# Weighting gathered rows on ScalarE, one activation per column and head, instead of one DVE product

### Which function is being tuned?

```python
def f(y):
    return jax.ops.segment_sum(y[src3] * e3, dst3, num_segments=N)
k1 = f(x)
k2 = f(x + dt * k1 / 3)
k3 = f(x + dt * (k2 - k1 / 3))
k4 = f(x + dt * (k1 - k2 + k3))
y = x + dt * 0.125 * (k1 + 3 * (k2 + k3) + k4)
```

### Which lines change?

In every hop ScalarE now waits for a block's gathers and multiplies them by the weights, with one activation for each of 8 columns and 4 heads: 32 activations of 32 features a partition, each with a per-partition scale. DVE no longer makes the product. Before it writes a `zt` buffer again, ScalarE waits until DVE has finished the block that used it (`us_set`) and has read its last column for the next block (`run_set`). In hop 0 ScalarE still copies the row numbers as before.

```diff
--- before.py
+++ after.py
@@ -1023,28 +1023,27 @@
 
                 @block.scalar
                 def _(act):
-                    if h == 0:
-                        for b in range(NB):
-                            act.wait_ge(g_in[b % 4], (slot(b, 4, h) + 1) * B * 16)
+                    for b in range(NB):
+                        act.wait_ge(g_in[b % 4], (slot(b, 4, h) + 1) * B * 16)
+                        if h == 0:
                             act.copy(far_row[:, b * B:(b + 1) * B], gxv(b % 4)[:, :, D].bitcast(I32)
                                      ).then_inc(row_kept, 1)
+
+                        if b >= 2:
+                            act.wait_ge(run_set, run0 + (b - 1) * B)
+                            act.wait_ge(us_set, done + b - 1)
+                        for j in range(B):
+                            for i in range(H):
+                                f = slice(i * HF, (i + 1) * HF)
+                                t = act.activation(zt[b % 2][:, j, f], gxv(b % 4)[:, j, f], ACT.Copy,
+                                                   scale=wt[:, b * B + j, i:i + 1])
+                        t.then_inc(z_set, 1)
 
                 @block.vector
                 def _(v):
                     for b in range(NB):
                         cs = slice(b * B, (b + 1) * B)
                         z = zt[b % 2]
-                        v.wait_ge(g_in[b % 4], (slot(b, 4, h) + 1) * B * 16)
-                        if h == 0:
-                            for i in range(H):
-                                f = slice(i * HF, (i + 1) * HF)
-                                t = v.scalar_tensor_tensor(z[:, :, f], gxv(b % 4)[:, :, f], 1.0,
-                                                           wt[:, cs, i].unsqueeze(2).to_broadcast([128, B, HF]),
-                                                           ALU.mult, ALU.mult)
-                            t.then_inc(z_set, 1)
-                        else:
-                            v.scalar_tensor_tensor(by_head(z), by_head(gxv(b % 4)), 1.0, per_head(wt, cs),
-                                                   ALU.mult, ALU.mult).then_inc(z_set, 1)
                         v.wait_ge(z_set, done + b + 1)
                         for j in range(B):
                             c = b * B + j
```

### What does the profiler show before the change?

How to read it: one execution, slowest core, us unless ns; L and a number is a source line. 1 busy time by engine, 2 the same in 40 slices (tenths; PEclk the granted TensorE clock), 3 DMA queues, 4 the chain that set the end, 5 groups by cost and what they waited for, 6 DMA issues and landing times. The chain is left out here.

```text
span 5081.7 us, 25791 instructions
## 1 busy us (share of the span) xinstructions
PE 957.8 (19%) x5636; PEld 783.3 (15%) x5636; DVE 2426.0 (48%) x7329; ACT 607.4 (12%) x1752; POOL 3156.7 (62%) x2952
## 2 busy tenths in 40 slices
PE   0355565656410016810000000000000000000000
PEld 0124554555410005500000000000000000000000
DVE  6993444444300008964553555545555554643333
ACT  0001111111100006810000000000000000003333
POOL 0006777777677770047775777767776777766666
PEclk9997778777755559955555555555555555555555
DMA  8002333333311116733332555545555443444554
GB/s 227 11 3 60 62 62 62 61 63 61 68 15 29 22 22 211 256 91 87 100 99 76 177 188 183 185 156 186 183 190 170 133 142 114 148 130 128 142 144 135
DMA packets 294505, 581.90 MB, mean 115 GB/s; under 512 B 118824, under 2 KB 147294, under 8 KB 294349
## 3 DMA queue, kind: packets, MB, share of 16 engines
q1 hardware_dynamic: 172669, 383.36, 22.1%
q0 software_dynamic: 116128, 169.55, 16.4%
q10 hardware_dynamic: 5552, 27.34, 1.6%
HBM read 332.26 MB, written 247.75 MB: 114 GB/s over the span
## 5 line engine op out<-in xcount | busy, mean ns | idle before, releaser
L1004 POOL DMA_INDIRECT gx<-u,far_row x1176 | 1271.9, 1082 | 411.6 <-issue 355.8
L1056 DVE SCALAR_TENSOR_TENSOR zt<-zt,cont 128x128 f32<-128x128 f32 x1564 | 552.1, 353 | 318.8 <-DVE zt L1056 115.4
L1004 POOL DMA_INDIRECT gx<-x,far_i x392 | 399.1, 1018 | 454.4 <-POOLq L781 312.5
L1128 POOL DMA_INDIRECT o_ag<-total,fin_idx x390 | 380.6, 976 | 177.5 <-issue 116.2
L800 POOL DMA_INDIRECT edge_s<-edge_d,edge_id x392 | 391.0, 997 | 141.0 <-issue 132.2
L552 POOL DMA_INDIRECT xs<-in_x_dram,node_idx x196 | 194.9, 994 | 440.4 <-POOLq L175 380.9
L1046 DVE SCALAR_TENSOR_TENSOR zt<-gx,wt 128x1024 f32<-128x1024 f32 x147 | 180.3, 1227 | 576.8 <-DMA gx<-u,far_row 557.8
L1021 PE MATMUL bank<-zt,chain 128*128 128x128 f32 x8 | 3.2, 501 | 2304.3 <-DVE zt L1056 2304.3
L544 POOL DMA_INDIRECT agg<-summed,sc_idx x196 | 319.9, 1632 | 156.2 <-issue 125.9
L1021 PEld LDWEIGHTS bank<-zt,chain 128*128 128x128 f32 x8 | 2.0, 311 | 2305.3 <-DVE zt L1056 2305.3
L734 ACT ACTIVATE o_log_v<-o_mv,eps_t 128x6 f32<-128x6 f32 x66 | 19.7, 298 | 2113.4 <-DVE o_mv L727 1792.3
(11 more groups left out here) (182 smaller groups left out, 3300.4 us busy)
## 6 DMA issues: line engine op xcount, KB each, us to landing
u<-us SPq DMA_DIRECT2D x147, 512.0 KB
total<-tn SPq DMA_DIRECT2D x147, 512.0 KB
tp<-total SPq DMA_DIRECT2D x98, 512.0 KB
agg<-zero ACTq DMA_DIRECT2D x49, 544.5 KB
ag<-agg SPq DMA_DIRECT2D x65, 396.0 KB
x<-normed SPq DMA_DIRECT2D x65, 387.0 KB
o_xc<-x SPq DMA_DIRECT2D x65, 387.0 KB
tp<-u SPq DMA_DIRECT2D x49, 512.0 KB
```

The costliest lines, as they stand in the source:

```text
L1004: g.indirect_dma_start(gx[b % 4][:, j * width:(j + 1) * width], None, source[:, :], bass.IndirectOffsetOnAxis(ap=idx[:, c:c + 1], axis=0)) ...
L1056: v.scalar_tensor_tensor(z[:, j, :], prev, cont[:, c:c + 1], z[:, j, :], ALU.mult, ALU.add).then_inc(run_set, 1)
L1128: g.indirect_dma_start(ag[s % 4][0:P, r, 0:D], None, total[2][:, :], bass.IndirectOffsetOnAxis(ap=at, axis=0)).then_inc(o_row[s % 4], 16)
```

### How long did it take before?

| | before |
|---|---|
| median of 3 runs | 5089.75 us (5084.69 to 5105.33) |
| the profiled execution | 5083.82 us |
| its span in the trace | 5081.7 us |
| GpSimd busy | 3156.7 us, 62% |
| DVE busy | 2426.0 us, 48% |
| ScalarE busy | 607.4 us, 12% |
| the four hops | about 2211 to 4505 us of the span |

### Faster or slower?

Change in run time: +1.5%.

| | before | after |
|---|---|---|
| median | 5095.88 us (10 runs, 5075.69 to 5111.12) | 5171.83 us (10 runs, 5155.11 to 5189.08) |
| ratio, 95% interval | 1 | 1.0151 (1.0128 to 1.0174) |
| span of the profiled execution | 5081.7 us | 5171.1 us |
| ScalarE busy | 607.4 us | 2028.3 us |
| DVE busy | 2426.0 us | 2181.1 us |

The change made the kernel slower by 1.5%. These are groups of the page of after: busy us, mean ns of one, then idle time before them and what ended most of it.

The account below looks back on a forecast made before the run. GpSimd's back-to-back gathers in the four hops were taken as the bound. From 5090 us, 88 less for the product's stall and 26 more at hop ends gave 5028, stated as 5038 us, range 5000 to 5120.

Parts of the forecast that it names:

- GpSimd sets the pace, and large DVE instructions hold its gathers: In the four hops: 1568 back-to-back gathers bound the time; large DVE instructions cost them 1.1 us a block.
- The product's stall is worth 88 us: In the hops' gathers: removing DVE's product saves 0.45 us in each of 196 blocks, 88 us.
- An activation repeats every 0.24 us, 7.7 us a block: On ScalarE: 32 activations of one operand and 32 columns, repeating every 0.24 us, take 7.7 us a block.
- It is hidden inside a hop: Inside each hop: ScalarE's 7.7 us a block stays under GpSimd's 10.7 us, so it adds no time there.
- The ends of hops cost 26 us more: At the four hop ends nothing hides ScalarE's work: 4 x (7.7 - 1.2) = 26 us more.
- The sum: Whole kernel: 5090 - 88 + 26 = 5028 us, given as 5038 because a little of the stall was kept.
- The strongest way to slower: On ScalarE: activations repeating every 0.34 us or more make it the bound, 11.4 us a block, 5185 us; slower had 0.19.

### Why was the prediction wrong?

The prediction was 5038 us, faster than before; the kernel took 5171.83 us, 1.5% more.

**The main cause.** ScalarE does not hold its undisturbed rate over 32 small activations a block. In stretches of 14 to 43 us, called spells here, they start 0.70 or 1.40 us apart instead of 0.213 us, though nothing that the trace shows holds them; over the four hops that is 550 us. In such a spell one block takes up to 32 us, GpSimd runs out of free gather buffers, and the engine that sets the pace stands still: all of its 32 stops for a free buffer stand four blocks behind a block with a spell. With DVE's chain of eight links a block cut down to one, 32 activations a block made the kernel 1.021 times the kernel before and 8 activations of about the same total busy time (with one constant factor in place of the weights) 0.9885 times: some 165 us for the number. Shortening those 8 from 6.6 us a block to 2.4 us changed nothing (0.9899).

**GpSimd sets the pace, and large DVE instructions hold its gathers: right.** The gathers stayed back to back except for buffer waits, and without the product they were shorter in sum in every run. (Eight gathers at 1.24 us are 9.92 us and not the 9.95 that were given; nothing hangs on it.)

**The product's stall is worth 88 us: over-sized.** It was 54 us (1671.0 to 1617.0 us of gathers), 0.28 us a block instead of 0.45. The `us` and `tn` instructions remained; one gather that started 0.11 us into `us` took 1.94 us. The Trainium skill, in "GPSIMD Engine Reference", section "1. Specifications", says that GpSimd shares its SBUF interfaces with VectorE and contends with DVE instructions that have two inputs in SBUF; the held gathers agree with that, for the large ones of 1.22 us.

**An activation repeats every 0.24 us, 7.7 us a block: right where ScalarE is undisturbed.** It was 0.213 us and 6.89 us. The Trainium skill, in "ScalarE: Activation LUTs", section "What ACT_TABLE_LOAD costs", gives 186 ns plus 0.833 ns an element, 93 ns for each per-partition operand, and 93 ns of overlap between two; an estimate from these figures, for 32 elements and one such operand, is 306 ns for one and 213 ns between two. The trace agrees, with 308 and 213.

**It is hidden inside a hop: the step that failed.** 6.89 us is under GpSimd's 10.7 us a block, but that compared a mean with a mean and took the repeat of a back-to-back row for the rate that ScalarE holds over thousands of small instructions; its blocks took 9.7 us on average and up to 32. The time that GpSimd waited for a free buffer rose from 42.8 to 147.0 us: 104 us that the sum did not have.

**The ends of hops cost 26 us more: under-sized.** From a hop's last gather to the next stage's first it was 37 us more in sum (112.6 to 149.3 us).

**The sum** with the measured terms is -54 + 104 + 37 = 87 us; the spans differ by 89 us. The range of 5000 to 5120 us had no room for a new wait. The strongest way to slower was named with a time near the outcome, 5185 us (its terms, 59 and 39 us over 5090, make 5188), but for another reason: a repeat of 0.34 us or more in every block. No steady repeat was that long; it was spells.

**What the trace of before could have told.** Its DVE chain shows the same spells in hops 0 and 3: links of 0.35 us start 1.40 us apart where the rest of the chain runs eight in 3.06 us, 195 us late in sum. With one link a block instead of eight the kernel before ran at 0.9809 of its time, GpSimd's idle time inside the hops fell from 43 to 0.5 us, the time between hops from 113 to 80 us, of which 11 us, 4 times 7 links of 0.385 us, is the shorter chain itself, and the gathers from 1671 to 1639 us.

**Moving the product would not have paid here even with few activations.** With 8 short ones and the full chain the gathers were 106 us shorter, and the kernel was 1.0052 times the kernel before, since DVE's chain then came late in hops 1 to 3, by 534 us. With 8 long ones, as busy as the 32, it was 1.0123 times, which the noise does not part from the 1.0151 of the change.

**What stays open** is what the spells are. They come without any hand-over: 32 activations a block beside the kernel before, from a constant tile and with nobody waiting for them, ran at 1.40 us each for whole blocks. Twice the gather buffers made them longer and the kernel slower (1.0281). And they are not only instructions that start late. With 8 activations and one link of the chain a block, the semaphore that hands the block to DVE rose up to 8.3 us after the last activation had ended, and the blocks came 11.2 us apart, 8 times 1.40 us, whether an activation took 0.39 or 0.92 us; these late signals stand behind the 50 us of idle time in hop 0 and part of the longer ends of hops, by which 8 short activations came to 0.9899 where the product on DVE with the same short chain gave 0.9809.

Late loading of instructions does not fit well. The packets of the instruction queue did go from 112 before to 160 after, and to 123 with 8 activations and the whole chain. But it would not explain why the signal of an instruction that has ended comes late, and in one run ScalarE started 87 activations 1.40 us apart within 120 us in which that queue moved nothing. The Trainium skill, in "Runtime: NRT & Kernel Launch", section "Instruction fetch mechanics", says that a sequencer streams its instructions through a small buffer by a DMA queue of its own, and that this is mostly hidden; the packets here give no sign against it. Why in some hops only DVE, in some only ScalarE is late was not found. Every run on record has its span from the profiler, so whether the spells are there without it is not shown either.

### What carries over to other kernels?

Before moving one large instruction to an idle engine as many small ones, count them, and look in the trace for stretches where small instructions of that or another engine start far apart with "issue" or their own predecessor as the releaser: the mean duration alone does not tell what a block of them will cost. Fewer and longer instructions can do the same work for less: with one link of the chain a block, 8 activations that repeat every 0.825 us cost 165 us less here than 32 that repeat every 0.213 us. But look at the other engines afterwards, for with the whole chain DVE's lateness took most of that gain. Look too at how long after an instruction's end the engine that waits for it starts. More buffers don't help an engine that is late by its own instructions; they made this kernel slower.

### What did the runs show of the hardware that was not expected?

- Small instructions on ScalarE or DVE can come in stretches on a grid of 0.70 us: activations 0.70 or 1.40 us apart instead of 0.213 us, links of DVE's chain 0.70 or 1.40 us instead of 0.385 us, blocks of DVE exactly 14.00 us apart for 220 us, 1.40 us for each of its ten instructions.
- A semaphore can rise long after the instruction that raises it has ended: 3.9 us in most late blocks with 8 long activations and one link a block, 8.2 us with 8 short ones, and DVE's link starts 0.10 us after the rise.
- With 8 activations a block DVE was late by 534 us and ScalarE by 20 us; with 32, ScalarE by 550 us and DVE by none to speak of. Taking small instructions from one engine let the other become late.
- The 128x1024 DVE instruction of 1.22 us holds a gather that starts 0.11 us into it until 0.83 us after its end (1.94 us instead of 0.94).
